# Paged attention on one core: output with queries on partitions, turned by VectorE once a sequence, and new values as eight 32-row products

## What was changed

The output product swaps its two operands: the turned probabilities are the weights and the values stream, so that queries, not head dimensions, lie on the partitions of the output, in four PSUM banks, one for each place in a half of the heads. The probabilities are no longer scaled. Once a sequence VectorE multiplies the output by the reciprocal sums (`normalize`, two pieces), and turns it in 32x32 blocks (`turn_out`, two halves); the rows of `woT` are permuted on the way in to fit. ScalarE's copy of the output is gone. The new values lie in their own tile without zeros, and their products, each over 32 rows, are made in one visit a sequence. The scores have one pair of PSUM banks instead of two, and the masked scores and the exponentials share one tile of eight slots. `load_keys` and `store` in SyncE's program are as they were, while `oT_ready`, on which `store` waits, is now raised by VectorE in `turn_out`.

```diff
-        OUT_BANK = 6
+        OUT_BANK = 4
+        OUT_LAG = (7, 8)
+        TURN_LAG = (10, 12)
...
             def load_new_v(b, par):
-                wait(sp, group_done, HALVES * (b - 1))
+                wait(sp, seq_done, b - 1)
...
-                    sp.dma_start(v[rows, par, GATHERS, :].rearrange("s (f c) -> s f c", f=HALVES)
-                                 [:, :, D * h:D * h + D], src[h]).then_inc(v_new_loaded[par], 16)
+                    sp.dma_start(v_new[rows, par, :, :], src[h]).then_inc(v_new_loaded[par], 16)
...
         def _(pool):
-                wait_all(pool, pool_passed, (mask_ready, b + 1), (group_done, HALVES * (b - 1)))
+                wait_all(pool, pool_passed, (mask_ready, b + 1), (pv_done, HK * (b - 1)))
...
         def _(act):
-                if n % HALF_HEADS == HALF_HEADS - 1:
-                    group, g_par = (PAIR // HALF_HEADS) * i + n // HALF_HEADS, (n // HALF_HEADS) % 2
-                    act.wait_ge(new_turned, group + 1)
-                    wait(act, group_done, group - 1)
-                    act.copy(probsT_new[:, g_par, :], ps[:, turn_bank(n, True), 0:P]).then_inc(probsT_new_ready, 1)
-            def group_out(i, n):
-                group, half = (PAIR // HALF_HEADS) * i + n // HALF_HEADS, (n // HALF_HEADS) % HALVES
-                wait(act, o_stored[half], 16 * (2 * i + n // HK))
-                act.wait_ge(group_done, group + 1)
-                act.copy(oT[:, half, :], ps[:, OUT_BANK + half, :]).then_inc(oT_ready, 1)
+            def new_turned_out(i, n):
+                group, g_par = (PAIR // HALF_HEADS) * i + n // HALF_HEADS, (n // HALF_HEADS) % 2
+                act.wait_ge(new_turned, group + 1)
+                wait(act, seq_done, 2 * i + n // HK)
+                act.copy(probsT_new[:, g_par, :], ps[:, NEW_BANK, 0:P]).then_inc(probsT_new_ready, 1)
             def step(i, n):
+                if (n - 6) % HALF_HEADS == HALF_HEADS - 1 and there(i, n - 6):
+                    new_turned_out(i, n - 6)
                 if there(i, n - 5):
                     turned_out(i, n - 5)
                 if there(i, n - 3):
                     exponentials(i, n - 3)
-                if there(i, n - 8) and (n - 8) % HALF_HEADS == HALF_HEADS - 1:
-                    group_out(i, n - 8)
                 if there(i, n):
                     split_high(i, n)
...
         def _(dve):
-            def invert_sum(i, n):
-                u = PAIR * i + n
+            def gather_new(i, n):
+                u, first = PAIR * i + n, (n - HALF_HEADS + 1) % SLOTS
+                group, g_par = (PAIR // HALF_HEADS) * i + n // HALF_HEADS, (n // HALF_HEADS) % 2
                 dve.wait_ge(probs_ready, u + 1)
-                dve.reciprocal(rsum[:, n % 4:n % 4 + 1], sums[:, n % 4:n % 4 + 1]).then_inc(rsum_ready, 1)
-            def scale(i, n):
-                u = PAIR * i + n
-                dve.wait_ge(rsum_ready, u + 1)
-                dve.tensor_scalar(probs[:, n % SLOTS, 0:CACHED], probs[:, n % SLOTS, 0:CACHED],
-                                  rsum[:, n % 4:n % 4 + 1], None, ALU.mult).then_inc(probs_scaled, 1)
...
+                wait(dve, new_turned, group - 1)
+                dve.tensor_copy(probs_new[:, g_par, :, :], probs[:, first:first + HALF_HEADS, CACHED:KEYS])\
+                   .then_inc(new_gathered, 1)
+                wait(dve, normalized, 2 * (2 * i + n // HK))
+                dve.reciprocal(rsum[:, g_par, :], sums[:, first:first + HALF_HEADS]).then_inc(rsum_ready, 1)
+            def normalize(i, n, side):
+                b, places = 2 * i + n // HK, slice(2 * side, 2 * side + 2)
+                dve.wait_ge(seq_done, b + 1)
+                dve.wait_ge(rsum_ready, HALVES * (b + 1))
+                wait(dve, oT_ready, HALVES * b)
+                dve.tensor_tensor(o_out[:, :, places, :].rearrange("q f h d -> q h f d"),
+                                  ps[:, OUT_BANK + 2 * side:OUT_BANK + 2 * side + 2, 0:HALVES * D]
+                                  .rearrange("q h (f d) -> q h f d", f=HALVES),
+                                  rsum[:, :, places].rearrange("q f h -> q h f").unsqueeze(3)
+                                  .to_broadcast([P, 2, HALVES, D]), ALU.mult).then_inc(normalized, 1)
+            def turn_out(i, n, half):
+                b = 2 * i + n // HK
+                dve.wait_ge(normalized, 2 * (b + 1))
+                wait(dve, o_stored[half], 16 * b)
+                dve.transpose(oT[:, half, :], o_out[:, half, :, :].rearrange("q h d -> q (h d)"))\
+                   .then_inc(oT_ready, 1)
...
             def step(i, n):
-                if there(i, n - 4):
-                    invert_sum(i, n - 4)
+                for lag, part in ((OUT_LAG, normalize), (TURN_LAG, turn_out)):
+                    for k, late in enumerate(lag):
+                        if (n - late) % HK == HK - 1 and there(i, n - late):
+                            part(i, n - late, k)
                 if there(i, n - 3):
                     mask_scores(i, n - 3)
-                if there(i, n - 4):
-                    scale(i, n - 4)
                 if there(i, n - 1):
                     split_low(i, n - 1)
+                if last_of_group(n - 4) and there(i, n - 4):
+                    gather_new(i, n - 4)
...
         def _(pe):
-                wait(pe, scores_masked, u - 1)
+                wait(pe, scores_masked, u)
...
-                    out = ps[:, 2 * par + part, 0:HALF_KEYS]
+                    out = ps[:, part, 0:HALF_KEYS]
...
-                    last = pe.matmul(ps[:, OUT_BANK + half, P * place:P * place + P],
-                                     v[:, b_par, j, D * (n % HK):D * (n % HK) + D], probsT[:, par, j, :],
-                                     start=(place == 0 and j == 0), stop=False)
+                    last = pe.matmul(ps[:, OUT_BANK + n % HALF_HEADS, out_cols(half)], probsT[:, par, j, :],
+                                     v[:, b_par, j, D * (n % HK):D * (n % HK) + D],
+                                     start=(half == 0 and j == 0), stop=False)
...
+            def weigh_new(i, n):
+                b, b_par = 2 * i + n // HK, (n // HK) % 2
+                pe.wait_ge(v_new_loaded[b_par], 16 * HALF_HEADS * (i + n // PAIR + 1))
+                for half in range(HALVES):
+                    pe.wait_ge(probsT_new_ready, HALVES * b + half + 1)
+                    for h in range(HALF_HEADS):
+                        rows = slice(SEQ * h, SEQ * h + SEQ)
+                        last = pe.matmul(ps[:, OUT_BANK + h, out_cols(half)], probsT_new[rows, half, :],
+                                         v_new[rows, b_par, half, :], start=False, stop=(half == HALVES - 1))
+                last.then_inc(seq_done, 1)
             def step(i, n):
                 if there(i, n):
                     score(i, n)
                 if there(i, n - 2):
                     turn_probs(i, n - 2)
+                if (n - 3) % HALF_HEADS == HALF_HEADS - 1 and there(i, n - 3):
+                    turn_new(i, n - 3)
                 if there(i, n - 3):
                     weigh(i, n - 3)
-                if (n - 3) % HALF_HEADS == HALF_HEADS - 1 and there(i, n - 3):
-                    weigh_new(i, n - 3, range(HALF_HEADS // 2))
-                if (n - 4) % HALF_HEADS == HALF_HEADS - 1 and there(i, n - 4):
-                    weigh_new(i, n - 4, range(HALF_HEADS // 2, HALF_HEADS))
+                if (n - 3) % HK == HK - 1 and there(i, n - 3):
+                    weigh_new(i, n - 3)
```

More of the change, by code:

```diff
@@ L499, in attend, with out_cols, turn_bank @@
         RING = 4
-        KEY_TILES = CACHED // P + 1
         BLOCKS = NPP + 1 + REP
         HALF_HEADS = HK // 2
-        HALF = HALF_HEADS * D
-        GATHERS = KEY_TILES - 1
+        GATHERS = CACHED // P
         HALVES = HK // HALF_HEADS
-        SLOTS = 4
+        SLOTS = 2 * HALF_HEADS
         HALF_KEYS = KEYS // 2
         SETUP_STEPS = 2
-        OUT_BANK = 6
-        def turn_bank(n, new=False):
-            return 4 + (n + n // HALF_HEADS + new) % 2
+        OUT_BANK = 4
+        OUT_LAG = (7, 8)
+        TURN_LAG = (10, 12)
+        def out_cols(half):
+            return slice(D * half, D * half + D)
+        def turn_bank(n):
+            return 2 + n % 2
+        NEW_BANK = turn_bank(HALF_HEADS - 1)
         CACHE_PARTS = 8
@@ L520, in attend @@
         kqlo = sb("kqlo", [P, RING, KEYS + P], F32R)
-        v = sb("v", [P, 2, KEY_TILES, HK * D])
+        v = sb("v", [P, 2, GATHERS, HK * D])
+        v_new = sb("v_new", [P, 2, HALVES, D])
         key_pos = sb("key_pos", [P, KEYS])
@@ L526, in attend @@
         seqlen_now = sb("seqlen_now", [P, 2])
-        page_of_row = sb("page_of_row", [P, BATCH * GATHERS], I32)
         row_in_page = sb("row_in_page", [P, 1])
@@ L530, in attend @@
         vrow_now = sb("vrow_now", [P, 2, GATHERS], I32)
-        scores = sb("scores", [P, 2, KEYS])
         nmax = sb("nmax", [P, 2])
@@ L534, in attend @@
```

(79 more changed lines are left out.)

## The program it belongs to

```python
q = rope(rmsnorm(x @ Wq.T)); k = rope(rmsnorm(x @ Wk.T)); v = x @ Wv.T
k_all = concatenate([k_cache[block_table], k], axis=1)       # 512 + 32 keys
v_all = concatenate([v_cache[block_table], v], axis=1)
scores = einsum('bqhd,bkhd->bhqk', q, k_all) * SCALE         # 4 query heads per key head
scores = where(valid, scores, -1e30)                         # cached keys past seqlen are masked
probs = softmax(scores)
o = einsum('bhqk,bkhd->bqhd', probs, v_all)
x = x + o.reshape(64, 32, 32 * 128) @ Wo.T                   # then three more residual layers
```

## Where the time went without the edit

| | before |
|---|---|
| time, median of 3 runs (lowest to highest) | 2394.07 us (2393.81 to 2395.64) |
| profiled execution, its own time | 2392.99 us |
| span of its trace | 2391.2 us |
| PE busy | 2295.1 us (96%) |
| PEld busy | 2069.8 us (87%) |
| DVE busy | 1749.1 us (73%) |
| ACT busy | 1646.7 us (69%) |
| POOL busy | 832.6 us (35%) |
| mean granted TensorE clock | 0.985 |

### One profiled run, no edit

The page is one execution under the profiler, slowest core; times in us unless marked ns, Lnnn a source line. Parts: engine busy times, 40 slices in busy tenths (PEclk is TensorE's granted clock), DMA queues, the critical chain, the costliest instruction groups (busy, mean ns, idle before and its releaser), DMA issues. The chain is left out here.

```text
span 2391.2 us, 53986 instructions
## 1 busy us (share of the span) xinstructions
PE 2295.1 (96%) x15264; PEld 2069.8 (87%) x15264; DVE 1749.1 (73%) x3873; ACT 1646.7 (69%) x4618; POOL 832.6 (35%) x824
## 2 busy tenths in 40 slices
PE   8999999982998999999999999999996999999998
PEld 7888888872998999999999999999994777777776
DVE  4299999994998999999999999999985322222222
ACT  4488888882897999999989999899985222222221
POOL 0033333332333333333333333333314444544443
PEclk9999999995999999999999999999998999999999
DMA  5234334336998888888888888888858333333331
GB/s 192 93 115 133 115 115 132 115 114 218 312 356 277 303 297 284 293 298 299 295 289 288 297 303 297 289 289 297 299 188 253 98 100 94 102 94 100 98 93 62
DMA packets 422285, 495.31 MB, mean 207 GB/s; under 512 B 39571, under 2 KB 342723, under 8 KB 419654
## 3 DMA queue, kind: packets, MB, share of 16 engines
q1 hardware_dynamic: 376454, 347.21, 44.0%
q0 software_dynamic: 45760, 147.31, 18.7%
HBM read 290.94 MB, written 88.08 MB: 159 GB/s over the span
## 5 line engine op out<-in xcount | busy, mean ns | idle before, releaser
L882 PE MATMUL banks<-a_probsT,a_v 128*128 128x128 f32 x4096 | 542.1, 276 | 6.3 <-ACT a_probsT L739 6.3
L882 PEld LDWEIGHTS banks<-a_probsT,a_v 128*128 128x128 f32 x4096 | 498.5, 192 | 6.5 <-issue 6.5
L705 POOL DMA_INDIRECT a_v<-in_v_rows,a_vrow_now x256 | 259.6, 1014 | 598.1 <-PE banks L896 536.0
L785 DVE TENSOR_TENSOR a_kqlo<-a_kqraw,a_kqhi 128x672 fp32r<-128x672 f32 x512 | 437.0, 854 | 33.2 <-ACT a_kqhi L723 33.2
L795 DVE CUSTOM_DVE_ANT_0 a_scores<-banks,a_mask 128x544 f32<-128x544 f32 x512 | 369.0, 721 | 71.0 <-PE banks L844 53.3
L723 ACT CAST a_kqhi<-a_kqraw 128x672 fp32r<-128x672 f32 x512 | 381.3, 745 | 34.3 <-DMA a_kqraw<-in_k_cacheT 26.5
L732 ACT ACTIVATE a_probs<-a_scores,a_nmax 128x544 f32<-128x544 f32 x512 | 387.5, 757 | 5.5 <-DVE a_nmax L795 2.9
L842 PE MATMUL banks<-a_kqhi 128*128 128x272 f32 x1024 | 339.7, 332 | 51.0 <-DVE a_kqlo L785 50.9
L739 ACT COPY a_probsT<-banks 128x512 f32<-128x512 f32 x512 | 301.2, 588 | 110.8 <-PE banks L858 110.8
L858 PE MATMUL banks<-a_ident,a_probs 128*128 128x128 f32 x2048 | 307.2, 273 | 0.1
L481 PE MATMUL banks<-p_wh,p_xh 128*128 128x512 f32 x768 | 299.7, 390 | 7.6 <-DVE p_wl L338 7.6
(11 more groups left out here) (119 smaller groups left out, 4233.4 us busy)
## 6 DMA issues: line engine op xcount, KB each, us to landing
a_kqraw<-a_kcache SPq DMA_DIRECT2D x880, 128.0 KB
q_scratch<-p_xstage SPq DMA_DIRECT2D x128, 256.0 KB, 2.8
a_kqraw<-q_scratch SPq DMA_DIRECT2D x64, 512.0 KB
o_scratch<-a_oT SPq DMA_DIRECT2D x128, 256.0 KB, 5.8
f_o_raw<-o_scratch SPq DMA_DIRECT2D x128, 256.0 KB, 2.9
a_kqraw<-in_k_cacheT SPq DMA_DIRECT2D x144, 128.0 KB
p_wraw<-in_w_all SPq DMA_DIRECT2D x12, 1024.0 KB, 5.4
v_scratch<-p_vout SPq DMA_DIRECT2D x32, 256.0 KB, 2.0
```

The source lines that it names most:

```text
L705: pool.indirect_dma_start(v[:, par, j, :], None, a["v_rows"], bass.IndirectOffsetOnAxis(ap=vrow_now[:, par, j:j + 1], axis=0))\
L785: dve.tensor_tensor(kqlo[:, n % RING, :].rearrange("d (j s) -> d j s", s=PSIZE), kqraw[:, par, :, n % HK, :], kqhi[:, n % RING, :].bitcast ...
L882: last = pe.matmul(ps[:, OUT_BANK + half, P * place:P * place + P], v[:, b_par, j, D * (n % HK):D * (n % HK) + D], probsT[:, par, j, :], s ...
```

## Measured

Slower: a run takes 14.8% more time than it did.

| | before | after |
|---|---|---|
| time, median | 2393.94 us (2392.45 to 2395.64) | 2748.94 us (2745.11 to 2751.03) |
| ratio, with 95% interval | | 1.1481 (1.1461 to 1.1501) |
| mean granted TensorE clock | 0.985 | 0.934 |

The change made the kernel slower by 355 us. The projection and the last stage are nearly as they were: up to 560 us TensorE was busy for 523.86 us before and 525.29 us after, and from the start of the last output product to the end of the trace it took 601.3 us before and 604.9 us after. The loss lies in the attention. These are the busy times of the stretch from 620 to 1660 us, first before and then after.

The account below looks back on a forecast made before the run. It took TensorE to bound the attention and SyncE's late store to decide: 3.8 us lost less 0.5 us, times 62 sequences, adds about 205 us, giving 2598 us, between 2490 and 2680.

Parts of the forecast that it names:

- The cause: SyncE's queue: the last four page loads wait behind a store held by VectorE's later turn, so ScalarE's cast runs late.
- How late the pages would be: ScalarE's cast: pages land at 1020.4, 5.2 us after the cast now runs, with about 1.5 us to land.
- The idle time of TensorE: TensorE in the attention: the product at 1018.06 starts near 1021.9, so about 3.8 us are lost a sequence.
- the sum of the loss per sequence: Attention: 3.8 us lost less 0.5 us from the 32-row products, 3.3 us times 62 sequences, about 205 us.
- The credit for the 32-row products: TensorE's eight 32-row products of a sequence overlap: 0.5 us a sequence taken off the loss, at best about 1 us.
- The way to the other side: VectorE runs ahead, pages come in time, overlapped products save about 0.9 us in 64 sequences: 2340 us; faster 0.07.

## Review

### Why the prediction had the right cause and too small a loss

The prediction said slower, 2598 us between 2490 and 2680; the kernel took 2748.94 us.

- **The cause, that the last four page loads stand in SyncE's order behind a store that now waits for VectorE's turn, is shown.** With the stores moved out of the page loads' way and nothing else changed, the changed kernel took 2387.51 us, so the 361 us between the two are that order. A wait put before the same four loads in the old kernel, with no other part of the change, took it from 2394.99 to 2911.5 us.
- **How late the pages would be was about right.** The prediction had the cast 5.2 us later than before; ScalarE waited 5.7 us a sequence. It put 1.5 us from the end of the issue to the pages' arrival, for which none of its rows stands; the trace has 1.93 us in the mean to the cast, and 1.52 us where the gather's transfers were moved away.
- **The idle time of TensorE was about right too.** It was put at 3.8 us a sequence. Idle per sequence is 8 x (1040 - 854.83) / 339 = 4.37 us in the changed kernel, and 8 x (1040 - 1022.69) / 444 = 0.31 us with the stores moved: 4.06 us from the stall. The stall begins one product earlier than the prediction had it: not the output product stops but the turning of the probabilities ahead of it, which starts 1.06 us after the late cast (1040.32 to 1041.38 us), where the prediction added 1.5 us.
- **The step that failed is the sum of the loss per sequence: it had no term for TensorE's clock.** Over the 3.3 us behind each stall the granted clock was 0.50 to 0.72, and behind one of them the eight records of an output product took 1.61 us in place of 1.06. Over the stretch from 620 to 1660 us TensorE was busy 8 x 854.83 / 339 = 20.17 us a sequence at a granted clock of 0.91, and with the stores moved, for the same products, 8 x 1022.69 / 444 = 18.43 us at 1.00. That is 1.74 us a sequence, 108 us in 62 sequences. Idle and clock together are 5.80 us a sequence, 360 us in 62, and 361 us were measured. The prediction's sum gave 205 us and 355 us were lost. Of the 150 us between them the clock is 108 us, the idle time above 3.8 us some 16 us, and a credit of 31 us of which 7.5 us came another 24 us. The Trainium skill, "TensorE: Matmul & The Clock Gate", in "Why this matters for your kernels", warns of idle gaps between bursts of products, after which the engine runs at half its clock; the trace agrees, with a granted clock of 0.50 from 1041.3 to 1044.6 us, right behind an idle gap of 5.18 us.
- **The credit for the 32-row products was right in kind and did not reach the end.** The prediction took 0.5 us a sequence off for them. With the new products in one visit, the next score product starts 0.66 us after the visit begins, and before it started 0.37 us after each of four visits a sequence: 4 x 0.37 - 0.66 = 0.82 us saved, 52 us in 64 sequences. But with the stores moved the kernel is only 7.5 us faster than before. There, over a pair of sequences, score products followed each other after 2.10 to 2.19 us in undisturbed units, but after 2.35 and 2.41 us in the two units in which VectorE's second turn falls, after 2.45 and then 2.27 us once in the pair, and after 2.14 and 2.15 us behind the two pieces of the normalising: with one pair of banks a score product waits for VectorE's masking of the one before. ScalarE also still waits for pages in 13 sequences of that stretch, 0.20 to 2.53 us, 14.5 us in all. These delays are read from that trace; no run took them away, so what ate the rest of the 0.82 us is argued and not shown.
- **The way to the other side that the prediction named, pages in time and 2340 us, did not come about.** The kernel with the stores moved mostly has its pages in time, by another cause, and took 2387.51 us.

The gather's earlier release is not the main cause, since the kernel with the stores moved has it as well and loses nothing; the same holds for the single pair of score banks and for VectorE's longer steps. The gather does lengthen the pages' landing, the time from the end of their issue to the cast: with the turns made one and two steps earlier, the landing grew from 1.93 to 3.60 us and the kernel gained 30 us (2718.88 us). With the gather released five products later it was 1.5 us, and the same earlier turns were worth 193.5 us, though at times (2982.73 and 2789.22 us) that a late gather had spoiled.

### What to carry to other kernels

When the work that raises a semaphore moves to another engine or a later step, look up everything that waits on it, above all queues that issue loads in order: a store that is harmless by itself held up every load behind it, and that order alone was worth 361 us here. Place the store where its data have long been ready, not between loads that a tight step needs. And when a stall opens a gap on TensorE, put the gap and the slow products behind it into the sum.

### What the runs showed of the hardware that was not expected

- A stall of 3.7 to 5.2 us cost TensorE about 1.7 us more behind it, through a granted clock of 0.50 to 0.72 over the next 3.3 us.
- Four page loads of 128 KB took 1.5 us from the end of their issue to the first use with no gather in the way, and up to 5.30 us with one. The Trainium skill, "DMA: Bandwidth & Descriptors", in "Issuing engines are not separate DMA queues", says that transfers of all issuing engines run interleaved on the same 16 DMA engines; here SyncE issued the pages and GpSimd the gather, and the landing went from 1.53 to 3.60 us with the place of the gather.
- Eight products of 32 rows, two records each, in four row groups and four banks, let the next product start after 0.66 us, which is less than half of the 1.48 us that four visits with full rows took (4 x 0.37 us).
